# A chunked recurrence on TensorE: some dots matmuls are issued again, and the second dots stand ahead of the state reads

**Trace summary.** One profiled execution on the slowest core, in us unless ns is written; L12 is line 12 of the kernel. 1 busy time (PEld: TensorE's weight loads), 2 busy tenths in 40 slices (PEclk: granted clock), 3 DMA queues, 4 the chain that ended last, 5 costly groups with the idle time before them and its releaser, 6 DMA issues.

```text
span 751.2 us, 12405 instructions; the slowest of 8 cores (734.7 to 751.2 us)
## 1 busy us (share of the span) xinstructions
PE 614.5 (82%) x4008; PEld 414.3 (55%) x4008; DVE 485.5 (65%) x1377; ACT 287.0 (38%) x662; POOL 321.2 (43%) x898
## 2 busy tenths in 40 slices
PE   3999877878877877887878867796766797999997
PEld 0333466767766766776767753363553345563333
DVE  4599286887688888768887685627587047570102
ACT  1566422434334443424433333335513760621111
POOL 5011185777677777757777651050061600200000
PEclk9999977978799998879978797999679899888887
DMA  3122400000000000000000002351000000840700
GB/s 88 42 64 64 140 1 1 1 2 1 2 1 3 1 1 2 1 2 1 3 0 1 2 1 72 125 183 61 17 1 1 12 1 20 267 156 1 247 5 8
DMA packets 12640, 30.06 MB, mean 40 GB/s; under 512 B 2544, under 2 KB 9328, under 8 KB 10272
## 3 DMA queue, kind: packets, MB, share of 16 engines
q1 hardware_dynamic: 12576, 29.26, 11.9%
HBM read 29.13 MB, written 0.13 MB: 39 GB/s over the span
## 4 chain that ended last, share of the span: by engine, by line
PE 43%; DVE 28%; issue 10%; ACT 9%; POOL 9%; DMA 1%; DVEq 0%; POOLq 0%; SPq 0%; ACTq 0%
PE PS L1565 5%; DVE scratch L1668 4%; PE PS L1191 3%; DVE PS L1696 3%; PE PS L1180 3%; PE PS L1124 3%; PE PS L1453 3%; DVE scratch L1920 3%; PE PS L1071 2%; PE PS L1544 2%; PE PS L1278 2%; PE PS L1149 2%; DVE scratch L1684 2%; PE PS L1498 2%; PE PS L1160 2%
## 5 line engine op out<-in xcount | busy, mean ns | idle before, releaser
L1124 PE MATMUL PS<-scratch 128*128 128x128 f32 x512 | 79.1, 291 | 2.4 <-DVE scratch L1687 1.6
L1124 PEld LDWEIGHTS PS<-scratch 128*128 128x128 f32 x512 | 69.6, 205 | 6.6 <-issue 5.0
L1684 DVE TENSOR_TENSOR scratch<-PS,scratch 128x512 f32<-128x512 f32 x64 | 44.0, 687 | 44.3 <-issue 40.2
L807 ACT ACTIVATE scratch<-PS 128x256 f32<-128x256 f32 x63 | 24.2, 384 | 119.5 <-PE PS L1160 119.4
L1160 PE MATMUL PS<-ident,scratch 128*128 128x128 f32 x126 | 29.0, 315 | 49.7 <-DVE scratch L1748 49.6
L1071 PE MATMUL PS<-xT,scratch 128*128 128x512 f32 x128 | 60.9, 626 | 3.0 <-ACT betaT L748 2.1
L1696 DVE TENSOR_TENSOR PS<-scratch,PS 128x96 f32<-128x96 f32 (+1 forms) x192 | 52.4, 273 | 11.8 <-POOL scratch L609 0.7
L1668 DVE SCALAR_TENSOR_TENSOR scratch<-PS,cw,scratch 128x511 f32<-128x511 f32 (+2 forms) x72 | 48.4, 741 | 13.5 <-ACT scratch L769 13.1
L1149 PE MATMUL PS<-scratch 128*128 128x72 f32 x252 | 45.6, 309 | 7.1 <-ACT scratch L807 1.4
L1191 PE MATMUL PS<-KQ,scratch 128*128 128x66 f32 (+1 forms) x240 | 41.8, 345 | 10.2 <-ACT scratch L859 10.2
L1135 PE MATMUL PS<-scratch 128*128 128x128 f32 x256 | 48.4, 333 | 1.6 <-POOL scratch L593 1.6
(11 more groups left out here) (282 smaller groups left out, 1486.9 us busy)
## 6 DMA issues: line engine op xcount, KB each, us to landing
scratch<-w_gate_up SPq DMA_DIRECT2D x10, 1024.0 KB, 9.8
scratch<-w_qkva SPq DMA_DIRECT2D x32, 128.0 KB, 2.1
kept<-w_gate_up SPq DMA_DIRECT2D x4, 1024.0 KB, 7.2
scratch<-w_down SPq DMA_DIRECT2D x10, 128.0 KB, 8.1
kept<-w_o SPq DMA_DIRECT2D x1, 1024.0 KB, 9.4
kept<-slots SPq DMA_DIRECT2D x1, 1024.0 KB, 5.6
KQ<-w_gate_up SPq DMA_DIRECT2D x1, 1024.0 KB, 5.0
VO<-w_gate_up SPq DMA_DIRECT2D x1, 1024.0 KB, 5.9
```

Of the source, the lines that this page charges most:

```text
L807: nc.scalar.activation(WT[:, m // NB % 2].rearrange("p g v -> p (g v)"), PS[:, W_BANK, 0:GN * P], ACT.Copy).then_inc(errors_turned_kept, 1)
L1124: ins = nc.tensor.matmul(PS[:, DOT_FIRST[m % 2], :].rearrange("p (a t s) -> p a t s", t=C, s=HALF)[:, :, :, s], pick[:, s, :], own_block[: ...
L1684: nc.vector.tensor_tensor(out=N[m % 3][:, :, :, 0:2 * QUAD], in0=PS[:, DOT_FIRST[m % 2], :].rearrange("p (y n c) -> p y n c", y=2, n=NP), ...
```

**Timings so far.**

- time, 3 runs: 751.66 us median (748.71 to 755.83)
- profiled execution: 753.0 us; spans of its cores 734.7 to 751.2 us
- the core shown (slowest): span 751.2 us, mean granted clock 0.877; the least loaded core has 734.7 us and 0.902
- busy, share of the span: PE 82%, DVE 65%, POOL 43%, ACT 38%
- waits of PE from 150 to 520 us: turned errors for VectorE 41.3 us; state reads for ScalarE's copy 8.8 us in 13 waits

**Task.**

```python
def step(S, ins):                       # S: heads x 128 values x 128 keys
    qt, kt, vt, at, bt = ins
    err = jnp.einsum('bhvk,bhk->bhv', S, kt) - vt
    Sn = at[..., None] * S - bt[..., None, None] * err[..., None] * kt[:, :, None, :]
    ot = jnp.einsum('bhvk,bhk->bhv', Sn, qt)
    return (Sn, ot)
_, oT = jax.lax.scan(step, S0, (tm(q), tm(k), tm(v), tm(a), tm(beta)))
```

**Patch.** Two things. In the first block of every chunk the first half of the second dots (`dots_second(m // 2 + 1, 0, HALF // 2)`, two matmuls) is issued between `errors_by_keys` and `state_reads`, not after `state_reads`. And in the second and fourth block of every chunk the first half of the kept-back dots (`dots_first(kept_back, 0, HALF // 2)`, two matmuls) is issued again: once more in the second block, twice more in the fourth, into the same place with the same values.

```diff
+        WARM = {1: 1, 3: 2}
...
                 if i == 0 and o > 0:
                     errors_by_keys(o)
+                if i == 0:
+                    dots_second(m // 2 + 1, 0, HALF // 2)
                 if i == 0 and o > 0:
                     state_reads(o)
...
-                if i == 0:
-                    dots_second(m // 2 + 1, 0, HALF // 2)
                 if i == 2 and m + 2 < NBLK:
                     dots_second(m // 2 + 1)
...
                 if i > 0 and kept_back < NBLK:
                     dots_first(kept_back, 0, HALF // 2)
+                    if i in WARM:
+                        for _ in range(WARM[i]):
+                            dots_first(kept_back, 0, HALF // 2)
                 if m + 1 < NBLK:
                     errors_turned(m)
```

**Outcome.** Change in run time: -4.6%.

The changed kernel takes 719.19 us (median of 4 runs, 714.54 to 720.11), beside 752.86 us (median of 4) for the kernel before. The ratio is 0.9544, with a 95% interval of 0.948 to 0.9608: 33.7 us less. The spans of its cores in the profiled execution are 709.0 to 718.0 us; before they were 734.7 to 751.2 us. In some executions the cores of one die, or of both, show a lower granted clock than the others and the time is some per cent longer: every ratio here leaves those executions out, and a run with only one execution without it has no ratio, only times.

The account below looks back on a forecast made before the run. The prediction took the ring through VectorE to bound three blocks of four, and TensorE the start of a chunk. Its sum was 751.7 - 9.5 + 1 - 15, about 728 us, between 710 and 745 us.

Parts of the forecast that it names:

- the gain by the clock: Recurrence: filled idle time spares TensorE about half of its falls to 1.2 GHz, 15 us on the slowest core.
- the gain by moving the second dots: Chunk's head: two matmuls moved into TensorE's idle 0.67 us shorten the path, 9 to 10 us over 15 chunks.
- the cost of the repeated matmuls: Second and fourth blocks: repeats overrun the idle waits by about 0.1 us in some chunks, 1 us in all.
- the 31 us of the prediction: Recurrence: what would be won if the clock fell in no chunk, 14 intervals times 2.2 us.
- about 0.6 us off the path: Chunk's head at full clock: the moved second dots, 0.61 us of work, fit whole into TensorE's idle 0.67 us.

**Why the prediction was right in sum although two of its terms were wrong.**

The forecast was 728 us, between 710 and 745 us, faster; the time is 719.19 us, 33.7 us less than before where 23.5 us were forecast. The direction and the range held. Of its three terms the gain by the clock (15 us) was too small, the gain by moving the second dots (9.5 us) did not come the way it was forecast, and the cost of the repeated matmuls (1 us) was not seen. That the sum came so near is in part luck: the 9.5 us that did not come were made up by the clock term, which was too small, and by 7 us behind the recurrence that the prediction did not count.

**The main cause: the repeated matmuls in the fourth block keep TensorE's clock up over the next chunk's head.** (A chunk is four blocks of 8 tokens; at its head TensorE reads the state against the chunk's keys and queries, the state reads.) The prediction said that filling the idle 1.74 us of the fourth block would spare some falls of the clock, half of them, for 15 us. The mechanism was right and the size too small: nearly all of the falls at chunk heads went. Slow groups of state reads (3.68 us at 1.2 GHz in place of 2.00 us) fell from 7 or 8 of 15 to none on seven cores and one on the eighth, and the recurrence between the first and the last group from 320.3 to 294.0 us on the median core, 26.3 us less. With the two repetitions of the fourth block alone it took 296.9 us (the kernel 714.1 us in its fastest execution); with the one of the second block alone 320.8 us, no gain. A fall that takes in the chunk's head lengthened the first block from 5.86 to 9.54 us. What there was to win was 28.8 us on the slowest core (320.0 us against 14 chunks of 20.8 us), not the 31 us of the prediction, which took the start of the last matmul of the last group for the start of that group.

The Trainium skill, page "TensorE: Matmul & The Clock Gate", Part 1 on the clock gate, says that the throttled state is the default and that activity releases it. The traces agree with it in the main: over the recurrence of the two kernels the clock is 0.50 or 1.00, it fell behind the idle 1.74 us, and more work in that stretch prevented the fall. They differ at the first chunk head, and there the measurement decides: with the move alone TensorE was busy without a break from 118 to 130 us, and the clock stayed at 0.50.

**The step that failed: "about 0.6 us off the path" for the moved second dots, 9 to 10 us over 15 chunks.** The prediction took the turned errors (the errors that TensorE transposes for the next product), which stand behind the state reads and the dots in TensorE's program, for the end of the path at a chunk's head. At full clock they are not. A chunk takes 20.8 us with and without the move. The chain of waits of the kernel before, in a chunk at full clock, had it:

```profile
254.72 1.14 PE PS L1180 x16
255.86 0.59 ACT scratch L859
256.50 2.01 PE PS L1191 x16
258.53 0.40 ACT scratch L866
...
259.07 0.31 POOL scratch L622
...
264.11 1.09 POOL scratch L466
...
267.44 0.33 POOL scratch L623
...
268.06 0.88 ACT scratch L799 x3
...
269.42 0.41 ACT scratch L807
```

Columns are start, length and what ran: L1180 is the errors times keys, L859 ScalarE's copy of the turned state, L1191 the state reads, L866 their copy, L622 to L466 GpSimd's products for this chunk and its decays for the next, L799 ScalarE's scaling of the state and L807 its copy of the turned errors. The path leaves the state reads by ScalarE's copy, runs through GpSimd for 9 us, from the end of the first block into the third, and comes back through ScalarE in the third block. The move does not make the state reads start earlier: they come 1.85 us after the start of the errors times keys in both kernels (254.65 to 256.50 us before, 246.85 to 248.70 us after). It does shorten the first block, and the third gives it back:

| us, VectorE's first step on the effects to the next | block 1 | 2 | 3 | 4 | sum |
|---|---|---|---|---|---|
| before, full clock | 5.86 | 5.02 | 4.98 | 4.93 | 20.8 |
| before, clock fell at the chunk's head | 9.54 | 5.02 | 4.91 | 4.92 | 24.4 |
| whole change | 5.56 | 5.03 | 5.30 | 4.92 | 20.8 |
| repetitions without the move | 5.86 | 5.03 | 5.00 | 4.92 | 20.8 |
| whole change, mask ahead of GpSimd's decays | 5.56 | 5.03 | 5.32 | 4.92 | 20.8 |

In the third block TensorE waits 0.49 us for GpSimd's mask of the Gram matrices. That this wait was not what gave the 0.30 us back is shown by the last line, where it is gone. That it is the path through GpSimd and ScalarE is read from the chains of waits, and was not tried by shortening that path.

**What the move does do** is another thing than was forecast. Alone it cut the recurrence to 306.6 us and the kernel to 738.67 us, beside 756.3 us in the same series, because its matmuls fill the 0.67 us in which TensorE waits for ScalarE's copy. Without them a fall lasted about 10 us and covered the state reads; with them it lasted about 3.5 us and was over before most of the reads, at every head but the first. A copy of the matmuls in the gap, the old ones left in place, did the same (309.5 us). With the repetitions there is hardly a fall left to shorten, so both together gain 26.3 us and not 13.7 + 24.8 us. On top of the repetitions the move took the recurrence from 295.46 to 294.04 us, and no gain in the time is shown: the fastest execution without the move took 711.17 us, the fastest of the whole change 714.54 us.

**The cost of the repetitions**, 1 us in the prediction, is not seen: the second block takes 5.02 us before and 5.03 us after. The prediction set 0.61 us of matmuls against an idle 0.51 us in the second block, but that row stands in a chunk whose head had run at 1.2 GHz; in a chunk at full clock TensorE idles 0.93 us there.

**What was left out: the slowest core.** The prediction counted on the recurrence alone. Between the two slowest cores it is worth 26.0 us of 33.2 us. The first state reads come 1.9 us later, and the part behind the recurrence is 9.1 us shorter (310.6 and 301.5 us). The median core gains nothing there (297.6 and 297.3 us). The two slowest cores of the kernel before had a granted clock of 0.81 from about 646 us on, nearly to the end. So it was in the profiles of five of the six experiments: cores with a stretch of 100 to 160 us in which the clock never rose above 0.81 took 306 to 311 us behind the recurrence, the others 293 to 299 us; which cores it was differed, and in the kernel with the mask moved it was all eight. In the changed kernel's profile no core had more than about 15 us of it at a time. That the change spares it is not shown: with the repetitions alone, which give nearly the same recurrence, two cores have it. The Trainium skill, page "TensorE: Matmul & The Clock Gate", Part 1, tells of a peak-current limiter that takes a whole die to 13/16 of the clock once three of its cores run dense matmuls. The value 0.81 agrees with it. The extent does not, and here the measurement decides: cores 0 and 1 of the same die had 1.00 from 680 to 720 us.

**What to carry to other kernels.**

Where TensorE alternates between short idle stretches and work, read its granted clock beside each idle stretch: matmuls that nobody needs can be the cheapest time in the program, if they fill the idle stretch ahead of the stage where TensorE is on the path. Put them there and not elsewhere: two of them in the wrong block did nothing, four in the right one gave 23 us. And before counting work moved out of a queue as time, follow the chain of waits through one whole period at each clock; the instruction that stands last in a queue need not be the one that the next stage waits for. Take the idle stretch that a filler is to fit into from a period at full clock too: here it was 0.93 us, and 0.51 us in the period before which the clock had fallen.

**What the runs showed of the hardware.**

Between the first chunk and the last, the clock of the kernel before fell to 1.2 GHz without TensorE ever being idle for longer than 1.74 us in a row. The stretches at 1.2 GHz were not all equal: at chunk heads about 10 us where the wait of 0.68 us for ScalarE's copy fell inside, about 3.5 us where it was filled. The first head is an exception that stays open: with the move alone the wait was filled, and yet the clock there stayed at 1.2 GHz for nearly 14 us on six of eight cores, on one of them with TensorE busy for 2.00 of every 2 us from 118 to 130 us. With a copy of the matmuls in the gap it stayed low for about 10 us at the first head of six cores and at the second of a seventh. Between the falls the same code ran for several chunks at 2.4 GHz, with the same idle stretches, so the idle stretch of the fourth block did not bring a fall each time; in the kernel before, 7 or 8 heads of 15 were hit. And the short falls in the third block, one to three a core with the whole change, were absent on all cores in the one profile in which TensorE no longer waited there for GpSimd's mask, although the idle time that went with that wait was only 0.49 us. The kernel before, whose wait there was 0.20 us, had two or three on each core, so that the wait is their cause is not shown.
